# Depthwise taps of a small tile by 64x64 tensor tiles, its crossing taps behind the scores, and a product of the largest tile made earlier

**Profile.** The page is one execution under the profiler, slowest core; times in us unless marked ns, Lnnn a source line. Parts: engine busy times, 40 slices in busy tenths (PEclk is TensorE's granted clock), DMA queues, the critical chain, the costliest instruction groups (busy, mean ns, idle before and its releaser), DMA issues.

```text
span 1744.1 us, 34032 instructions; the slowest of 8 cores (1714.3 to 1744.1 us)
## 1 busy us (share of the span) xinstructions
PE 1364.5 (78%) x14488; PEld 773.4 (44%) x14488; DVE 1519.4 (87%) x1135; ACT 1111.0 (64%) x2383; POOL 148.0 (8%) x175
## 2 busy tenths in 40 slices
PE   0003988798788888888988987988788599999996
PEld 0002234445444444544544454445443365666576
DVE  5786888898898898898988988988979979999993
ACT  0000558879779869779778787797575354565641
POOL 0000000100100011001001011000000010111100
PEclk9999989899989989999988898898898688999998
DMA  9997457566576576666675575665645367888763
GB/s 306 345 346 251 133 130 189 121 160 161 137 166 136 138 177 139 152 176 145 146 182 132 141 179 123 165 136 131 164 125 120 96 166 164 178 198 190 182 117 66
DMA packets 44808, 288.15 MB, mean 165 GB/s; under 512 B 7920, under 2 KB 9072, under 8 KB 25200
## 3 DMA queue, kind: packets, MB, share of 16 engines
q0 software_dynamic: 24336, 132.66, 38.8%
q1 hardware_dynamic: 20320, 153.31, 26.8%
HBM read 147.00 MB, written 25.18 MB: 99 GB/s over the span
## 4 chain that ended last, share of the span: by engine, by line
PE 57%; ACT 16%; DMA 12%; issue 9%; DVE 6%; SPq 0%; ACTq 0%; POOLq 0%; POOL 0%; DVEq 0%
PE psum L501 19%; PE psum L506 10%; DMA u_mem<-x_img 6%; PE psum L525 6%; PE psum L565 5%; ACT junk L846 4%; PE psum L573 4%; ACT product_mem L876 4%; PE psum L676 3%; PE psum L659 3%; PE psum L644 3%; ACT u_mem L803 2%; DMA result<-product_mem 2%; DMA conv_mem<-product_mem 2%; DVE result L1139 2%
## 5 line engine op out<-in xcount | busy, mean ns | idle before, releaser
L1139 DVE SCALAR_TENSOR_TENSOR conv_mem<-u_mem,taps,conv_mem 128x1024 f32<-128x1024 f32 (+1 forms) x599 | 947.8, 1656 | 80.3 <-DMA conv_mem<-product_mem 74.9
L501 PE MATMUL psum<-x_ring,w_main 128*128 128x512 f32 (+1 forms) x1104 | 464.4, 670 | 139.1 <-ACT u_mem L803 118.3
L803 ACT ACTIVATE u_mem<-psum,u_bias 128x512 f32<-128x512 f32 x382 | 241.6, 687 | 142.2 <-PE psum L506 135.4
L1139 DVE SCALAR_TENSOR_TENSOR result<-u_mem,taps,result 128x1024 f32<-128x1024 f32 (+1 forms) x146 | 254.3, 1777 | 50.8 <-DMA result<-product_mem 38.7
L501 PEld LDWEIGHTS psum<-x_ring,w_main 128*128 128x128 f32 (+1 forms) x1104 | 143.4, 179 | 323.7 <-ACT u_mem L803 178.6
L506 PE MATMUL psum<-x_ring,w_rest 64*128 64x512 f32 (+1 forms) x1104 | 244.9, 656 | 0.0
L876 ACT ACTIVATE product_mem<-u_mem,taps 128x2048 f32<-128x2048 f32 (+1 forms) x153 | 238.0, 1576 | 2.3 <-DMA result<-product_mem 1.2
L421 POOL DMA_DIRECT2D conv_mem<-product_mem x107 | 92.2, 862 | 1131.1 <-ACT product_mem L876 1116.9
L573 PE MATMUL psum<-qk_mem 128*96 128x192 f32 x1024 | 175.2, 330 | 11.1 <-ACT qk_mem L826 11.1
L573 PEld LDWEIGHTS psum<-qk_mem 128*96 128x96 f32 x1024 | 164.7, 164 | 28.8 <-ACT qk_mem L826 14.6
L846 ACT ACTIVATE junk<-conv_mem 128x256 f32<-128x256 f32 x416 | 168.2, 421 | 1.4 <-ACT junk L846 0.4
(11 more groups left out here) (122 smaller groups left out, 1266.4 us busy)
## 6 DMA issues: line engine op xcount, KB each, us to landing
conv_mem<-product_mem POOLq DMA_DIRECT2D x53, 1024.0 KB, 7.9
x_ring<-x_k SPq DMA_DIRECT2D x34, 1536.0 KB, 8.2
u_mem<-x_img SPq DMA_DIRECT2D x23, 2048.0 KB, 19.4
conv_mem<-product_mem POOLq DMA_DIRECT2D x54, 512.0 KB, 7.5
x_ring<-x_v SPq DMA_DIRECT2D x18, 1536.0 KB, 7.7
result<-product_mem POOLq DMA_DIRECT2D x20, 1024.0 KB, 8.1
out_dram<-x_own SPq DMA_DIRECT2D x16, 768.0 KB, 11.1
out_dram<-result POOLq DMA_DIRECT2D x16, 768.0 KB, 12.3
```

Source lines behind the costliest of these rows:

```text
L501: pe.matmul(to, w_main[:, col:col + width], x_ring[:, x_set % 2, s:s + 3:2, :], start=True, stop=False)
L803: ins = act.activation(rows, bank, ACT.Identity, bias=u_bias[:, i:i + 1])
L1139: dve.scalar_tensor_tensor(acc, u[m][:, (g + dy) % 4, :, dx:dx + W], taps[:, i, k:k + 1], acc, ALU.mult, ALU.add).then_inc(taps_done[m], 1)
```

**Timings so far.**

| | us |
|---|---|
| three runs, median (lowest to highest) | 1750.81 (1740.78 to 1777.7) |
| the profiled execution: its time, and the span of its slowest core | 1746.01, 1744.1 |
| spans of the 8 cores | 1714.3 to 1744.1 |
| busy in the span: TensorE, VectorE, ScalarE, GpSimd | 1364.5, 1519.4, 1111.0, 148.0 |
| mean of one tap matmul of q_rest (4608 records) | 0.434, 120.4 in all |
| VectorE idle before its taps, ended by a DMA of products | 74.9 and 38.7 |

**Reference program.**

```python
v = _gn(x)                                             # group norm, 32 groups
qkv = jnp.einsum('oc,bchw->bohw', qkv_w, v)            # 1x1, 192 -> 576
qkv = conv(qkv, dw_w, padding='SAME', groups=576)      # 3x3 depthwise
q, k, v = jnp.split(qkv, 3, axis=1)
q, k, v = (t.reshape(b, 8, 192, -1) for t in (q, k, v))
q, k = _l2norm(q), _l2norm(k)
attn = softmax(jnp.einsum('bhcn,bhdn->bhcd', q, k) * temperature)
out = jnp.einsum('bhcd,bhdn->bhcn', attn, v).reshape(b, 192, 256, 256)
x = x + jnp.einsum('oc,bchw->bohw', proj_w, out)
```

**Modification.**

`diag` holds 64x64 diagonals, not 32x32. The tap product takes two slots (512 columns) with one matmul of a 64x64 tile, into banks 2 and 3 alone, and is emptied by two copies of 512 columns, not four of 256. In odd rows its crossing taps (the middle row of taps, which write the other half's bank) come after the row's scores. ScalarE's order is changed: the third product of k0 is made after the first pixels of k0, not after those of q0; k0's two products of three rows ahead stand together; in even rows the next row's first fill group is moved out within this row, and the products of q0 and k_rest come after the squares of q_rest. GpSimd's order of additions is k0, q0, k_rest throughout. The norms of q_rest are stored by two DMAs for four.

```diff
-        diag = sb("diag", [P, len(TAPS), GROUP])
+        diag = sb("diag", [P, len(TAPS), REST])
...
             for r in range(1, ROWS1):
-                add_products(["q0", "k_rest", "k0"] if r >= 3 else DVE_TILES, r)
+                add_products(DVE_TILES, r)
...
-                        if "u" in pairs:
-                            pe.wait_ge(pair_evac, 4 * pairs.pop("u") - 2)
-                        filled["u"] = f + 1
...
                 for dx in range(3):
-                    for i in range(4):
-                        half, e = i // 2, i % 2
-                        bank, over = (2 * (1 - half) + e, 1 - half) if crossing else (2 * half + e, ahead)
-                        rows = slice(GROUP * i, GROUP * (i + 1))
-                        for s in range(OWN):
-                            mm = pe.matmul(psum[GROUP * s:GROUP * (s + 1), bank, 0:W], diag[rows, 3 * dy + dx, :],
-                                           u["q_rest"][rows, (r // 2 + over) % U_RING["q_rest"], s, dx:dx + W],
+                    for half in range(2):
+                        bank, over = (3 - half, 1 - half) if crossing else (2 + half, ahead)
+                        rows = slice(REST * half, REST * (half + 1))
+                        for n in range(2):
+                            mm = pe.matmul(psum[REST * n:REST * (n + 1), bank, :], diag[rows, 3 * dy + dx, :],
+                                           u["q_rest"][rows, (r // 2 + over) % U_RING["q_rest"], 2 * n:2 * n + 2, dx:dx + W],
                                            start=start and dx == 0, stop=stop and dx == 2)
...
                 first_conv(groups[4])
-                make_scores(r)
                 if r % 2 and r + 1 < ROWS1:
-                    convolve_row_pair(r + 1)
+                    convolve_row_pair(r + 1, 0)
+                    make_scores(r)
+                    convolve_row_pair(r + 1, 1)
+                else:
+                    make_scores(r)
...
-                for n in range(4):
-                    act.activation(conv["q_rest"][0][:, n, :], psum[:, n, 0:W], ACT.Identity).then_inc(pair_evac, 1)
+                for n in range(2):
+                    act.activation(conv["q_rest"][0][:, 2 * n:2 * n + 2, :], psum[:, 2 + n, :].rearrange("p (s w) -> p s w", s=2),
+                                   ACT.Identity).then_inc(pair_evac, 1)
...
-            def take_step(r, fills):
+            def take_step(r, fills, after):
 
                 groups = fill_groups(r, fills)
                 ahead = r + 3 < ROWS1
-                take_u(groups[0])
+                if r == 0 or r % 2 == 0:
+                    take_u(groups[0])
                 take_pixels("k0", r, (0, 1))
-                square("k0", r, 0)
+                if r + 2 < ROWS1:
+                    end_products(DVE_TILES, r + 2)
                 take_u(groups[1])
                 take_pixels("k0", r, (2, 3))
-                square("k0", r, 1)
+                square("k0", r, 0)
                 take_u(groups[2])
                 take_pixels("q0", r, (0, 1))
-                if r + 2 < ROWS1:
-                    end_products(DVE_TILES, r + 2)
+                square("k0", r, 1)
                 if r % 2 == 0:
                     take_pixels("q_rest", r, (0, 1))
                     take_pixels("k_rest", r, (0, 1))
                     take_u(groups[3])
                     take_u(groups[4])
-                    square("q0", r)
-                    square("k_rest", r)
                     if ahead:
                         product("k0", r + 3, 0)
+                        product("k0", r + 3, 1)
+                    square("q0", r)
+                    take_u(after)
+                    square("k_rest", r)
                     square("q_rest", r)
+                    if ahead:
+                        begin_products(("q0", "k_rest"), r + 3)
                 else:
...
                     if ahead:
                         product("k0", r + 3, 0)
-                if ahead:
-                    product("q0", r + 3, 0)
-                    product("q0", r + 3, 1)
-                if r % 2 and r + 1 < ROWS1:
-                    take_row_pair(r + 1)
-                if ahead:
-                    product("k_rest", r + 3, 0)
-                    product("k_rest", r + 3, 1)
-                    product("k0", r + 3, 1)
+                        product("k0", r + 3, 1)
+                        product("q0", r + 3, 0)
+                        product("q0", r + 3, 1)
+                    if r + 1 < ROWS1:
+                        take_row_pair(r + 1)
+                    if ahead:
+                        product("k_rest", r + 3, 0)
+                        product("k_rest", r + 3, 1)
```

More of the change, by code:

```diff
@@ L392, in store_norms @@
                 sp.dma_start(q_norms[0:P, :], inv[:, at["q0"]:at["q0"] + OWN]).then_inc(norms_stored, DMA)
-                rest = q_norms[P:C, :].rearrange("(e c) s -> c e s", e=2)
-                for s in range(OWN):
-                    sp.dma_start(rest[:, :, s], inv[GROUP * s:GROUP * (s + 1), at["q_rest"]:at["q_rest"] + 2]).then_inc(norms_stored, DMA)
-                sp.wait_ge(norms_stored, 8 * DMA)
+                for n in range(2):
+                    sp.dma_start(q_norms[P:C, 2 * n:2 * n + 2],
+                                 inv[REST * n:REST * (n + 1), at["q_rest"]:at["q_rest"] + 2]).then_inc(norms_stored, DMA)
+                sp.wait_ge(norms_stored, 6 * DMA)
                 sp.dma_start(row_scale[:, :], q_norms.rearrange("(h c) s -> (c s) h", h=HEADS)).then_inc(scales_loaded, DMA)
@@ L511, in free_small @@
                 if "small" in pairs:
-                    pe.wait_ge(pair_evac, 4 * pairs.pop("small"))
+                    pe.wait_ge(pair_evac, 2 * pairs.pop("small"))
                 if small_index[f] >= 2:
@@ L527, in tap_tiles, with convolve_row_pair @@
                                            start=start and dx == 0, stop=stop and dx == 2)
                 return mm
[L530 to L542, removed]
+            def convolve_row_pair(r, part):
+                if part == 0:
+                    if r == 0:
+                        pe.wait_ge(diag_made, 1)
+                    pe.wait_ge(u_evac, u_count(r + 3, "q_rest"))
+                    if "small" in filled:
+                        pe.wait_ge(small_evac, filled["small"])
+                    tap_tiles(r, False, 0, 0, start=True)
+                    tap_tiles(r, False, 1, 2).then_inc(pair_half, 1)
+                else:
+                    pe.wait_ge(pair_half, r // 2 + 1)
+                    tap_tiles(r, True, None, 1, stop=True).then_inc(pair_ready, 1)
+                    pairs["small"] = r // 2 + 1
@@ L548, in convolved @@
                 if m == "q_rest":
-                    pe.wait_ge(pair_evac, 4 * (r // 2 + 1))
+                    pe.wait_ge(pair_evac, 2 * (r // 2 + 1))
             def to_pixels(m, r, fills):
@@ L563, in to_pixels, with make_scores @@
                         if m == "q_rest":
-                            to = small_bank(f).rearrange("p (q s e c) -> p q e s c", q=2, s=OWN, e=2)[:, a // 2, a % 2]
+                            to = small_bank(f).rearrange("p (q n s c) -> p q s n c", q=2, n=2, s=2)[:, a // 2, a % 2]
                         mm = pe.transpose(to, conv_of(m, r)[:, s, P * half:P * (half + 1)], ident[:, :])
                     mm.then_inc(small_ready, 1)
-            def make_scores(r):
-                pe.wait_ge(small_evac, max(small_index["k_rest", r, 1], small_index["q_rest", r - r % 2, 1]) + 1)
-                for h in range(HEADS):
+            def make_scores(r, heads_of=range(HEADS)):
+                if 0 in heads_of:
+                    pe.wait_ge(small_evac, max(small_index["k_rest", r, 1], small_index["q_rest", r - r % 2, 1]) + 1)
+                for h in heads_of:
                     heads = slice(HC * h, HC * (h + 1))
@@ L577, in make_scores @@
                                        skip_group_check=True)
-                mm.then_inc(scores_done, 1)
+                if HEADS - 1 in heads_of:
+                    mm.then_inc(scores_done, 1)
             def by_pixels(r, fills):
@@ L607, in _ @@
                 if r == 0:
-                    convolve_row_pair(r)
+                    for part in range(2):
+                        convolve_row_pair(r, part)
                 if r == 2:
@@ L838, in square @@
                 if m == "q_rest":
-                    act.wait_ge(pair_evac, 4 * (r // 2 + 1))
+                    act.wait_ge(pair_evac, 2 * (r // 2 + 1))
                 at = r // 2 if m == "q_rest" else r
@@ L951, in _ @@
                 if r:
-                    take_step(r - 1, step_fills1[r])
+                    take_step(r - 1, step_fills1[r], fill_groups(r, (step_fills1 + step_fills2[:1])[r + 1])[0])
                 else:
@@ L994, in exps @@
                 ins.then_inc(exps_ready, 1)
-            take_step(ROWS1 - 1, step_fills2[0])
+            take_step(ROWS1 - 1, step_fills2[0], [])
             act.wait_ge(sums_ready, 1)
```

(8 more changed lines are left out.)

**Predicted.** VectorE was to bound the new cycle at 60.4 us, TensorE falling by 5 + 2 + 1 and perhaps 3 us; taken as 62.5, 5.8 us less in some 15 cycles, 87 us off 1750: 1663 us, between 1635 and 1706.

**Outcome.** New time over old: 0.9719, so faster.

| | before | after |
|---|---|---|
| median us (lowest to highest) | 1750.63 (1740.78 to 1777.7) | 1698.46 (1696.83 to 1700.05) |
| ratio, 95% interval | 1 | 0.9719 (0.9697 to 0.9742) |
| span of the profiled execution | 1744.1 | 1696.9 |
| the cycle of two rows that is shown | 68.3 | 64.85 |
| thirteen cycles in a row, mean (shortest to longest) | 67.97 (65.6 to 69.2) | 64.88 (64.8 to 65.3) |

The kernel became 2.8% faster, 52 us. (Every ratio leaves out executions in which the cores of one die ran some per cent longer at a lower granted clock, or which came out over 1.5% above the fastest of the same kernel.) The cycle shown is 3.45 us shorter, the mean of thirteen 3.09 us; in some 15 cycles the latter comes to 46 us, and the spans of the two profiled executions differ by 47.2 us. So nearly all of the gain lies in the scores phase.

What follows compares the result with a forecast made beforehand.

Steps and rivals of the forecast that it cites:

- 1 us for its copies: Behind the tap product on TensorE: using two banks, not four, the next group need not wait for its evacuation; 1 us.
- VectorE's stall of 7.84 us bounds the cycle, and an earlier product takes some 7 us away: VectorE, scores phase: k0's last product, ready some 7 us earlier, lands its DMA about when needed; about 7 us a cycle.
- TensorE's wait of 5.3 us goes, as ScalarE empties the banks earlier: TensorE at 683.41 waits 5.30 us for ScalarE, which makes products before emptying banks; emptying them earlier saves 5 us.
- The tap product needs 9.8 us for 11.7: Tap product on TensorE: 72 records instead of 288, at 1.09 us per eight, take 9.8 us instead of 11.7.
- The groups behind the waits run at the lower clock: TensorE after its ScalarE wait and the tap product: four matmuls take 3.78 and 3.75 us, elsewhere 1.9; perhaps 3 us saved.
- The other side: TensorE gets the lower clock longer, its pair with ScalarE still needs 67 us, VectorE stalls elsewhere; about 1735 us.
- The forecast cycle of 62.5 us: Two-row cycle of the scores phase: VectorE bounds it at 60.4 us, ScalarE and TensorE close behind; taken as 62.5.

**Why the time fell within the range, and by less than forecast.**

The forecast was 1663 us, between 1635 and 1706, by 5.8 us out of each of some 15 cycles of two rows (68.3 us long). Measured were 1698 us and 3.45 us in the cycle shown, 3.1 us in the mean of thirteen. That the time lies in the range is luck in part: the two largest terms, 7 us for VectorE's stall and 5 us for TensorE's wait, did not come, and the tap product, put at 1.9 us and 1 us for its copies, gave 3.7 us.

**The main cause.** The gain is that of the tap product of q_rest on TensorE. With the new tap product alone, ScalarE's order as before, the kernel ran at 0.967 of the time before (0.962 to 0.972), with everything at 0.972. With the new order of ScalarE alone it ran at 1.011. In the cycle shown, taps and scores fell from 17.06 to 13.37 us, by 3.7 us; the cycle as a whole became 3.45 us shorter, so all else together gave nothing.

**"VectorE's stall of 7.84 us bounds the cycle, and an earlier product takes some 7 us away": failed.** The stall was an effect. VectorE's products come out of the order in which TensorE and ScalarE hand two banks to and fro; as long as that pair needs 68 us a cycle, VectorE, with 60.4 us of work, waits somewhere. With the product earlier and the old tap product, VectorE stalled 8.13 us for the very same product and nothing was gained. With the new tap product and k0's product as late as before, its stalls fell to 2.27 and 1.98 us. After the whole change it stalled 1.05 and 4.57 us in the two rows shown.

**"TensorE's wait of 5.3 us goes, as ScalarE empties the banks earlier": failed, and it is this step that cost the 35 us.** ScalarE did empty the first group of the next row earlier, but waited 1.95 us for it, and then did 7.5 us of squares and products in one piece. TensorE could use only some 3 us of these for its next group, then needed ScalarE to copy the k0 pixels, and waited 5.55 us, and 0.98 more. The forecast looked at the emptying of the banks that TensorE waited for before, and not at the next copy that TensorE needs behind it. Its terms would have brought TensorE's cycle to 57.3 to 60.3 us (it says 58 to 60); the wait that stayed kept it at 64.85. With 1.6 us of squares moved out of that piece the kernel ran at 0.960 of the time before, and with 2.2 us of products moved into the wait of 1.95 us as well, at 0.945: 1652 us and a cycle of 61.3. The forecast cycle of 62.5 us, bound by VectorE, was there to be had, but not by the order that the change chose.

**"The tap product needs 9.8 us for 11.7": right in kind, too small.** It takes 5.26 and 2.74 us, each up to the next instruction's start, 8.0 in all. The forecast took 1.09 us for every eight records; they came every 0.89 us. The gain is not in the matmuls: the 288 small records were busy for 7.38 us. It lies in 3.29 us between them, in which TensorE issued nothing, and in the wait of 1.03 us for the four copies behind them. The split of the crossing taps has hardly a part in it: with all taps behind the scores the kernel ran at 0.974 (0.9705 to 0.9775).

**"The groups behind the waits run at the lower clock": right.** The granted clock is 0.50 in both before, 1.2 GHz. Behind the taps, where TensorE had stood still for 2.23 and 1.03 us, it rose to 1.00 with these waits gone, and four matmuls take 1.98 us for 3.75. But the new order spends it again: behind the wait of 5.55 us the transposes run at 0.50 too, and the stretch of the odd row up to the taps is 1.89 us longer, which is what the even row up to the odd row's first group had won (1.88). The Trainium skill ("TensorE: Matmul & The Clock Gate", Part 1) says that the clock falls to 1.2 GHz after TensorE has been idle; the trace agrees, with 0.50 behind idle stretches of 5.30 and 5.55 us.

**The other side,** a TensorE held at the lower clock by the longer columns, did not come: the mean granted clock of a cycle is 0.92 for 0.90. What this view said of VectorE, that it would stall elsewhere while the other two set the cycle, did come in part.

The product of k0 made earlier is no idle part of the change for all that. Within the new order, with that product put back, the kernel ran at 0.995 of the time before, and ScalarE waited 35 us in all, up to 4.1 at once, for the DMA that reads the product buffer.

**What to carry to other kernels.**

A stall of the fullest engine is the bound only if nothing slower feeds it: compare the cycle's length with each engine's work plus its waits for the neighbour with which it shares buffers. When work is reordered, count from the instruction that frees a buffer to the next one that the neighbour needs, and lay the work in between where this engine waits anyway: 3.8 us of ScalarE's work put into its own waits brought 46 us here, nearly as much as the whole change. Parts of a change that look independent may be repairs of each other, so time them apart.

**What the hardware showed beyond this.**

Short matmuls in a row met idle stretches that the profile lists as "issue". TensorE's timeline of the kernel before, the end of one tap product and three later ones whole:

```profile
709.20 3.42 PE L525 MATMUL psum<-u_mem,diag 32*32 32x256 f32 x128 [1.06 <-issue]
714.85 1.15 PE L525 MATMUL psum<-u_mem,diag 32*32 32x256 f32 x26 [2.23 <-issue]
...
838.89 5.41 PE L525 MATMUL psum<-u_mem,diag 32*32 32x256 f32 x236
846.58 1.39 PE L525 MATMUL psum<-u_mem,diag 32*32 32x256 f32 x52 [2.29 <-issue]
906.38 4.80 PE L525 MATMUL psum<-u_mem,diag 32*32 32x256 f32 x223
914.05 2.38 PE L525 MATMUL psum<-u_mem,diag 32*32 32x256 f32 x65 [2.86 <-issue]
974.73 4.76 PE L525 MATMUL psum<-u_mem,diag 32*32 32x256 f32 x210
981.58 3.31 PE L525 MATMUL psum<-u_mem,diag 32*32 32x256 f32 x78 [2.09 <-issue]
```

The gap is not where the program waits between direct and crossing taps (after 192 records). It moves by 13 records a cycle (236, 223, 210), and where two fall into one product, as in the first two lines, they are 128 records apart, with as many weight loads 256 instructions. Over the kernel they come to 41.5 us of idle time before the taps; with 72 records in place of 288 the idle time before the taps is 0.1 us. The Trainium skill ("Runtime: NRT & Kernel Launch", Instruction fetch mechanics) says that instructions are fetched in blocks of 256 and that this is mostly hidden. The spacing agrees with the blocks; hidden it was not, here, where a record came every 25.6 ns (7.38 us for 288). That the gaps are waits for the fetch is argued from their places; no run made them alone.
